# Attention A of a hybrid block: both products of a rotation in one VectorE instruction, their sum on GpSimd

## The chip, the cores and the metric

The kernel runs on one core of a Trainium2 chip. The metric is device time in microseconds (us) for one execution of the whole program. Engines are named as in the profile: PE is TensorE (PEld its weight loads), DVE is VectorE, ACT is ScalarE, POOL is GpSimd, SP is SyncE, which here issues DMAs.

## The reference, cut to what matters

The block computes, on x of shape (8, 512, 128), four residual stages: attention A, a mixture of experts, attention B, the same mixture again. Only attention A is touched. It is linear attention with a rotary embedding:

```python
x = x + attn_a(layernorm(x), W_qkv, W_out)

def attn_a(x, W_qkv, W_out):
    q, k, v = split_heads(x @ W_qkv)               # 16 heads of 8
    q = q * cos + rotate_half(q) * sin             # a rotation: two products and a sum
    k = k * cos + rotate_half(k) * sin
    q_feat = elu(q * SCALE) + 1
    k_feat = elu(k) + 1
    kv = einsum('bhtd,bhtv->bhdv', k_feat, v)
    denom = maximum(einsum('bhtd,bhd->bht', q_feat, k_feat.sum(2)), 1e-6)
    return merge_heads(einsum('bhtd,bhdv->bhtv', q_feat, kv) / denom) @ W_out
```

The mixture picks the top 2 of 8 experts for each token, sends tokens to their experts' pages, runs each page through its expert, and gathers the results; a shared expert runs beside it.

## The kernel before, in words

Everything is float32. Attention A goes through the 8 batches of 512 tokens one after the other, in steps 1 to 9 of a software pipeline (`A_STEPS`); step b works on batches b-1, b, b+1 and b+2 at once. Every engine runs its own written list of instructions in order, and semaphores tie the lists together; there is no scheduler. What an engine does in step b is in `a_vector_step`, `a_scalar_step`, `a_tensor_step` and the loop of `attn_a_pool`.

Weights with their halves turned are held beside the plain ones, so that PE delivers q and the turned q in PSUM banks 0 and 1 (`a_project_q`, L270 and L271), and k and the turned k in banks 2 and 3 (L275). A rotation (`a_rotate`) is then, on DVE, two products of 128x512 from a bank and a table (L340, twice) and their sum in SBUF (L342), which waits for both. The sum is read by ACT (`a_exponential`: Relu L418, Exp L420), and DVE joins the sum and the exponential into the feature (`a_feature`, L348). There is one rotation for q and one for k in each batch, 16 in all, named q(1), k(1), q(2) and so on below.

The steps that the prediction touches, in DVE's order in step b: the normalized x of batch b+1 (x_hat, L197); the block-diagonal k-v sums of batch b-1 (L316, L317); rotation k(b); the division for batch b-1 (L322, L324, L327), which reads the numerators that PE makes (L249); feature q(b) (L348); the statistics of batch b+2 (L180, L185, L187); feature k(b) (L348); in some steps the low part of an expert input (L1206); rotation q(b+1); the residual add of batch b-1 (L334); in steps 2 to 5 the statistics of the first expert stage (L1188 to L1193), whose reciprocal root POOL computes (f_rstd, L1015) before DVE goes on with L1199.

ACT copies, in order, v of a batch (L426) behind the exponential of q(b+1), then the turned x_hat (xT, L210), then (steps 3 to 6) the normalized rows L904, the exponential of k(b), L910, L913 and the attention output L413. PE turns x_hat (L204) only after the copy L426, then does the numerators L249, the projections of q, the turn of the expert rows (L732), the output (L259, L263), the projections of v and k (L275), the router logits (L743) and the k-v sums L242. From step 7 on DVE also routes the first half of the tokens (L1239 and on, behind ACT's L920); its last instruction, rows_of L1367, lets POOL send the tokens (L1033).

POOL's list in this stage is short: for each batch the reciprocal root (rstd, L191), f_rstd, one memset of zero rows (L451), which SP's last two stores of zeros wait for, and in steps 4 to 6 a few conversions (L460, L464, L466).

Of the kernel before, what the change touches and what calls it, by code (L numbers as in the profile page):

```python
# [17 lines left out]
ALU = mybir.AluOpType  # L18
# [3 lines left out]
B, T, D = 8, 512, 128  # L22
# [69 lines left out]
def build(nc, x_in, ins, out):  # L92

    ctx = ExitStack()
    with ctx:
        def sb(name, shape, dtype=F32):
            return ctx.enter_context(nc.sbuf_tensor(name, shape, dtype))

        def sem(name):
            return ctx.enter_context(nc.semaphore(name))  # L100

        psum = ctx.enter_context(nc.psum_tensor("psum", [128, 8, 512], F32))

        def bank(n, width=512):
            return psum[:, n, 0:width]
# [24 lines left out]
        def signals(engine, prefix, passed=1.0, **steps):  # L130


            made = [(sem(f"{prefix}_{name}"), k) for name, k in steps.items()]
            starts[engine] += [(s, int(k * passed)) for s, k in made if int(k * passed)]
            return [s for s, _ in made]
# [15 lines left out]
        den, rec = (ring_b[:, k * T:k * T + TT * H].rearrange("p (t h) -> p t h", t=TT) for k in (9, 10))  # L151
# [60 lines left out]
        def num_den(first_bank):  # L212
# [2 lines left out]


        a_q, a_vm, a_kv, a_sum, a_num, a_oT, a_y = signals("tensor", "a", q=1, vm=1, kv=1, sum=1, num=1, oT=1, y=1)
        a_prod, a_rope, a_feat, a_bd, a_den, a_rec, a_o, a_x = signals(
            "vector", "a", prod=4, rope=2, feat=2, bd=2, den=1, rec=1, o=1, x=1)
        a_below, a_exp, a_v, a_oTc = signals("scalar", "a", below=2, exp=2, v=1, oTc=1)  # L220
        na = Norm("a", a_kv, 1)
        q_prod = ring_a[:, 0:2 * T].rearrange("p (a n) -> p a n", a=2)
        k_prod = ring_a[:, 2 * T:4 * T].rearrange("p (a n) -> p a n", a=2)
# [13 lines left out]
        def a_sums(pe, b):  # L237

            pe.wait_ge(a_feat, 2 * b)
            pe.wait_ge(a_v, b)  # L240
            for t in range(TT):
                mm = nc.tensor.matmul(bank(5, D + 1), tiles(k_feat)[:, t, :], v_ones[:, (b - 1) % 2, t, :],  # L242
                                      start=t == 0, stop=t == TT - 1)
            mm.then_inc(a_sum, 1)

        def a_numerators(pe, b):
            pe.wait_ge(a_bd, 2 * b)
            for t in range(TT):
                mm = nc.tensor.matmul(num_den(5)[:, t, 0:D + H], tiles(q_feat)[:, t, :], kv_bd,  # L249
                                      start=True, stop=True)  # L250
            mm.then_inc(a_num, 1)

        def a_output(pe, b):
            pe.wait_ge(a_o, b)
            pe.wait_ge(na.xT_ready, min(b, B) + 1)
            if b <= B:
                pe.wait_ge(a_v, b + 1)
            for t in range(TT):
                mm = nc.tensor.transpose(tiles(bank(7))[:, t, :], o_tok[:, t, :], ident[:])  # L259
            mm.then_inc(a_oT, 1)  # L260
            pe.wait_ge(a_oTc, b)
            for t in range(TT):
                mm = nc.tensor.matmul(tiles(bank(5))[:, t, :], oT[:, t * 128:(t + 1) * 128], w["w_a"][:, 5 * D:6 * D],  # L263
                                      start=True, stop=True)
            mm.then_inc(a_y, 1)

        def a_project_q(pe, n):
            pe.wait_ge(na.xT_ready, n + 1)
            pe.wait_ge(a_prod, 4 * n - 2)
            nc.tensor.matmul(bank(0), w["w_a"][:, 0:D], xT[:], start=True, stop=True)  # L270
            nc.tensor.matmul(bank(1), w["w_a"][:, 3 * D:4 * D], xT[:], start=True, stop=True).then_inc(a_q, 1)  # L271

        def a_project_tokens(pe, n, weight):
            for t in range(TT):
                mm = nc.tensor.matmul(tiles(bank(n))[:, t, :], xT[:, t * 128:(t + 1) * 128], weight, start=True, stop=True)  # L275
            return mm

        def a_tensor_step(pe, b):
            if b <= B:
                pe.wait_ge(a_v, b)  # L280
                if b > 1:
                    pe.wait_ge(a_oTc, b - 1)
                a_project_tokens(pe, 7, w["w_a"][:, 2 * D:3 * D]).then_inc(a_vm, 1)
                pe.wait_ge(a_prod, 4 * b)
                a_project_tokens(pe, 2, w["w_a"][:, D:2 * D])
                a_project_tokens(pe, 3, w["w_a"][:, 4 * D:5 * D]).then_inc(a_kv, 1)
            if 1 <= b - AHEAD - 1 <= ffn_1.early:
                ffn_1.tensor_logits(pe, b - AHEAD - 1)
            if b > 1:
                pe.wait_ge(a_x, b - 1)  # L290
                a_sums(pe, b)
            if b < B:
                pe.wait_ge(a_v, b + 1)
                na.tensor_turn(pe, b + 1, 7)
            if b > 1:
                a_numerators(pe, b)
            if b == 8:
                ffn_1.tensor_ranks(pe, 0)
            if b < B:
                a_project_q(pe, b + 1)  # L300
            if 1 <= b - AHEAD <= ffn_1.early:
                ffn_1.turn(pe, b - AHEAD)
            if b > 1:
                a_output(pe, b)

        def attn_a_tensor(pe):
            na.tensor_turn(pe, 1, 7)
            a_project_q(pe, 1)
            for b in A_STEPS:
                a_tensor_step(pe, b)  # L310
# [25 lines left out]
        def a_rotate(v, b, n, prod, first_bank, table):  # L336

            v.wait_ge(a_feat, 2 * b + n - 1)
            for m in range(2):
                nc.vector.tensor_tensor(prod[:, m, :], bank(first_bank + m), table[:, m, :], ALU.mult).then_inc(a_prod, 1)  # L340
            v.wait_ge(a_prod, 4 * b + 2 * n + 2)
            nc.vector.tensor_tensor(prod[:, 0, :], prod[:, 0, :], prod[:, 1, :], ALU.add).then_inc(a_rope, 1)  # L342

        def a_feature(v, b, n, prod, e, feat):

# [4 lines left out]
        def a_rotate_q(v, n):  # L350
            v.wait_ge(a_q, n + 1)
            a_rotate(v, n, 0, q_prod, 0, rope_q)
# [5 lines left out]
        def a_vector_step(v, b):  # L358
# [6 lines left out]
            if b <= B:  # L365
                v.wait_ge(a_kv, b + 1)
                a_rotate(v, b, 1, k_prod, 2, rope_k)
# [80 lines left out]
        def attn_a_pool(p):  # L448

            na.pool_rstd(p, 1)  # L450
            nc.gpsimd.memset(x_res[:, B * TT * D:], 0.0).then_inc(set_zero, 1)  # L451
            na.pool_rstd(p, 2)
            for b in range(1, B + 1):
                if b + 2 <= B:
                    na.pool_rstd(p, b + 2)
                if 1 <= b - AHEAD + 1 <= ffn_1.early:
                    ffn_1.pool_rstd(p, b - AHEAD + 1)
                if b == 4:
                    p.wait_ge(loaded, 16 * len(rest_loads))
                    nc.gpsimd.tensor_copy(const["earlier"][:], earlier_room).then_inc(split_low, 1)  # L460
                if b in (5, 6):
                    g = b - 5
                    whole, high, low = w["w_expert"][:, g * INNER:(g + 1) * INNER], w_shared[:, g, 0, :], w_shared[:, g, 1, :]
                    nc.gpsimd.tensor_copy(high, whole).then_inc(split_high, 1)  # L464
                    p.wait_ge(split_high, g + 1)
                    nc.gpsimd.tensor_tensor(low, whole, high.bitcast(F32), ALU.subtract).then_inc(split_low, 1)  # L466
            sends = (0, 4, 8, 12, 14, 2 * ffn_1.tiles(0))
            for k in range(len(sends) - 1):
                ffn_1.send(p, 0, sends[k], sends[k + 1])
                if ffn_1.first_late + k <= B:  # L470
                    ffn_1.pool_rstd(p, ffn_1.first_late + k)
# [42 lines left out]
        table = sb("table", [1, 2, PAGES], I32)  # L514
# [1715 lines left out]
        @block.gpsimd  # L2230
        def _(p):
            start(p, "pool")
            nc.gpsimd.memset(neg_half[:], -0.5).then_inc(setup, 1)
            nc.gpsimd.memset(v_ones[:, :, :, D:D + 1], 1.0).then_inc(setup, 1)
            nc.gpsimd.memset(eps_once[:], EPS).then_inc(setup, 1)
            nc.gpsimd.memset(eps_twice[:], 2 * EPS).then_inc(setup, 1)
            p.wait_ge(setup, SETUP)
            attn_a_pool(p)
            ffn_1.pool(p)
            log_attn.pool(p)  # L2240
            ffn_2.pool(p)
# [72 lines left out]
```

## Time and profile before

| | us |
|---|---|
| median of 3 runs | 1077.15 |
| lowest and highest of them | 1073.49, 1079.67 |
| profiled execution: span from first to last instruction | 1063.2 |
| DVE busy | 739.8 (70%) |
| PE busy | 851.5 (80%) |
| POOL busy | 549.6 (52%) |
| ACT busy | 565.3 (53%) |

The profile is of one execution. It gives that execution's span and not its device time; the three timed runs are 10.3 to 16.5 us longer than the span, which is what lies around it. Attention A fills the stretch from about 16 to about 121 us of the span, and the sends of tokens to the experts start at its end. All moments below are microseconds from the start of the span. In rows of the timeline and of the waits, the bracket at a row's end is how long the engine was idle before the instruction, and what ended that idle time.

### The profile page before, as it was taken

How to read it: one execution, taken by the hardware profiler on the slowest of the kernel's cores; microseconds unless marked ns; L12 is line 12 of the kernel's file. 1: busy time of each engine (PE TensorE's matmuls, PEld its weight loads, DVE VectorE, ACT ScalarE, POOL GpSimd, SP SyncE). 2: the span in 40 equal slices, each digit the busy share in tenths (PEclk: the TensorE clock that was granted, in tenths of full speed). 3: DMA queues.
4: the chain of work that ended last, by engine and by line, in shares of the span. 5: the costliest groups of instructions: out<-in, count | busy, mean ns of one | idle time of the engine just before them, and what ended most of it. 6: DMA issues, size and time to landing. Idle time of an engine off the chain costs nothing.

```text
span 1063.2 us, 21402 instructions
## 1 busy us (share of the span) xinstructions
PE 851.5 (80%) x7419; PEld 570.4 (54%) x7419; DVE 739.8 (70%) x1570; ACT 565.3 (53%) x797; POOL 549.6 (52%) x758
## 2 busy tenths in 40 slices
PE   4777477899985768888878888889888767899890
PEld 3666466799972333333333333333444346799890
DVE  4988845465564569798878887788878835455574
ACT  2444152233345679787877888788763332233230
POOL 1111385880555655666533333333413787788784
PEclk9989678999996899999999999999877788999896
DMA  9970012133346756564736263632210021132434
GB/s 294 273 104 2 15 38 70 61 98 101 106 116 177 223 166 191 158 186 144 197 100 199 85 207 107 195 105 61 80 40 11 31 77 40 39 91 81 138 119 132
DMA packets 114120, 123.84 MB, mean 116 GB/s; under 512 B 13297, under 2 KB 76273, under 8 KB 113889
## 3 DMA queue, kind: packets, MB, share of 16 engines
q1 hardware_dynamic: 96224, 100.54, 33.9%
q0 software_dynamic: 8416, 17.29, 5.2%
q10 hardware_dynamic: 9376, 4.65, 1.5%
q8 instruction: 63, 1.03, 0.4%
q14 instruction: 41, 0.33, 0.1%
HBM read 59.71 MB, written 62.72 MB: 115 GB/s over the span
## 4 chain that ended last, share of the span: by engine, by line
PE 45%; DVE 18%; issue 14%; POOL 9%; DMA 6%; ACT 5%; SPq 3%; DVEq 0%; POOLq 0%; ACTq 0%
PE psum L1775 7%; PE psum L820 7%; PE psum L1727 5%; DVE ring_b L1993 4%; PE psum L1759 4%; PE psum L834 4%; POOL x_sorted L1033 3%; POOL y_token L1057 2%; PE psum L1793 2%; POOL pause_room L478 2%; PE psum L772 2%; PE psum L783 2%; DVE parts L2000 2%; PE psum L743 2%; SPq L2141 1%
## 5 line engine op out<-in xcount | busy, mean ns | idle before, releaser
L1993 DVE TENSOR_SCALAR ring_b<-psum 128x1024 int32<-128x1024 int32 x160 | 195.0, 1222 | 66.4 <-PE psum L1727 65.6
L1867 ACT ACTIVATE ring_a<-psum 128x1024 f32<-128x1024 f32 x160 | 163.1, 1024 | 82.7 <-PE psum L1727 79.1
L2104 POOL TENSOR_SCALAR_AFFINE_SELECT ring_b<-ring_b 128x512 f32<-128x512 f32 (+1 forms) x112 | 84.7, 770 | 213.6 <-ACT ring_b L1873 213.4
L1873 ACT ACTIVATE ring_b<-ring_b 128x1024 f32<-128x1024 f32 x160 | 168.4, 1053 | 41.5 <-DVE ring_b L1993 41.1
L1985 DVE TENSOR_SCALAR ring_a<-ring_a 128x1024 f32<-128x1024 f32 x160 | 120.9, 760 | 22.3 <-ACT ring_a L1867 22.3
L1727 PE MATMUL psum<-stacks 32*128 32x128 f32 (+3 forms) x1024 | 102.3, 384 | 41.2 <-DVE ring_b L1993 21.9
L1727 PEld LDWEIGHTS psum<-stacks 32*128 32x128 f32 x1024 | 58.8, 191 | 131.3 <-issue 74.8
L935 ACT ACTIVATE ring_b<-psum 128x512 f32<-128x512 f32 x72 | 42.6, 591 | 112.8 <-PE psum L820 79.3
L1775 PE MATMUL psum<-ring_b,values 128*32 128x256 f32 (+3 forms) x1024 | 89.9, 460 | 9.1 <-POOL ring_b L2104 5.6
L2104 POOL TENSOR_SCALAR_AFFINE_SELECT ring_a<-ring_a 128x512 f32<-128x512 f32 (+1 forms) x112 | 81.2, 738 | 27.0 <-DVE ring_a L1985 26.9
L1078 POOL DMA_INDIRECT r_rows<-y_sorted,rows_of x64 | 69.5, 1086 | 49.3 <-DMA y_sorted<-y_out 36.9
L834 PE MATMUL psum<-w_expert,ring_b 128*128 x568 | 85.7, 285 | 10.3 <-issue 4.1
L1431 DVE TENSOR_TENSOR ring_b<-psum,ring_b 128x512 f32<-128x512 f32 x72 | 49.2, 683 | 64.2 <-ACT ring_b L935 51.5
L1759 PE MATMUL psum<-ring_a,ones_s 128*32 128x256 f32 (+3 forms) x1024 | 89.7, 458 | 3.1 <-POOL ring_a L2104 2.1
L1775 PE MATMUL psum<-ring_b,ones_s 128*32 128x256 f32 (+3 forms) x1024 | 91.6, 466 | 0.0
L1033 POOL DMA_INDIRECT x_sorted<-r_rows,rows_of x64 | 63.5, 992 | 51.1 <-DVE rows_of L1367 34.2
L834 PEld LDWEIGHTS psum<-w_expert,ring_b 128*128 128x128 f32 x568 | 73.0, 194 | 17.7 <-issue 17.5
L1057 POOL DMA_INDIRECT y_token<-y_out,token_of x71 | 70.7, 995 | 22.2 <-POOL pause_room L478 18.0
L478 POOL MEMSET pause_room<- 128x256 f32 x220 | 75.8, 345 | 0.3
L820 PE MATMUL psum<-ring_a,ring_b 128*128 128x128 f32 x576 | 72.0, 280 | 3.6 <-issue 3.6
L1033 POOL DMA_INDIRECT x_marked<-r_rows,rows_of x64 | 63.1, 986 | 20.9 <-POOL pause_room L478 16.0
L820 PEld LDWEIGHTS psum<-ring_a,ring_b 128*128 128x128 f32 x576 | 69.0, 196 | 5.0 <-issue 5.0
(211 smaller groups left out, 1478.6 us busy)
## 6 DMA issues: line engine op xcount, KB each, us to landing
stack_q<-parts SPq DMA_DIRECT2D x32, 256.0 KB
stack_ky<-parts SPq DMA_DIRECT2D x32, 256.0 KB
stacks<-stack_q SPq DMA_DIRECT2D x64, 128.0 KB
stacks<-stack_ky SPq DMA_DIRECT2D x64, 128.0 KB
stack_k<-parts SPq DMA_DIRECT2D x32, 256.0 KB
stacks<-stack_k SPq DMA_DIRECT2D x64, 128.0 KB
stack_qr<-parts SPq DMA_DIRECT2D x32, 256.0 KB
stacks<-stack_qr SPq DMA_DIRECT2D x64, 128.0 KB
```

The costliest lines, as they stand in the source:

```text
L478: nc.gpsimd.memset(pause_room[:], 0.0).then_inc(paused, 1)
L820: mm = nc.tensor.matmul(bank(2 * (k % 2) + g)[:, at:at + 128], w_pages[i % 4][:, g * INNER + c * 128:g * INNER + (c + 1) * 128], x_turned[ ...
L834: mm = nc.tensor.matmul(tiles(bank(4))[:, i % 4, :], hidden[:, self.items.index(("pair", j)) % 8, at:at + 128], w["w_expert"][:, bass.ds(s ...
L1033: nc.gpsimd.indirect_dma_start(out=out, out_offset=bass.IndirectOffsetOnAxis(ap=rows_of[:, n, at + t:at + t + 1], axis=0), in_=row, in_off ...
L1727: mm = nc.tensor.matmul(bank(2 * pair + j % 2)[:, column:column + width], keys[rows, s, kb * 128:(kb + 1) * 128], queries[rows, s, q0:q0 + ...
L1759: mm = nc.tensor.matmul(psum[32 * j:32 * j + 32, 4, q0:q0 + width], ones_s[:, s, :], exps[:, n % RING, j, column:column + width], start=i ...
L1775: mm = nc.tensor.matmul(psum[32 * j:32 * j + 32, into, q0:q0 + width], weight, ring[:, m % RING, j, column:column + width], start=i == 0, ...
L1867: nc.scalar.activation(exps[:, n % RING, 2 * u:2 * u + 2, :], psum[:, first:first + 2, :], ACT.Exp, scale=SCALE).then_inc(self.exp, 1)
L1873: nc.scalar.activation(part, part, ACT.Ln, bias=1.0).then_inc(self.ln, 1)
L1985: nc.vector.tensor_scalar(part, part, CLIP_LO, CLIP_HI, ALU.max, ALU.min).then_inc(self.clip, 1)
L1993: nc.vector.tensor_scalar(ring[:, m % RING, HEADS_B[u][0]:HEADS_B[u][1] + 1, :].bitcast(I32), psum[:, first:first + 2, :].bitcast(I32), 0x ...
L2104: ins = nc.gpsimd.affine_select(out=part, in_=part, pattern=[[0, part.ap[1][1]], [1, 128]], compare_op=ALU.is_ge, fill=0.0, base=0, channe ...
```

## The change

A rotation becomes one DVE instruction: both products at once, 128x1024, over two neighbouring PSUM banks and the table's two halves. The sum moves to POOL, in a new function `a_add_turned`, and the semaphore `a_rope`, on which ACT waits, is now raised by POOL. The product semaphore counts one per rotation where it counted two, and PE's waits on it are halved to match. POOL's list gets the 16 sums: q(1) ahead of the memset, then in turn k(b) ahead of the reciprocal root of batch b+2, and q(b+1) behind it.

```diff
-            for m in range(2):
-                nc.vector.tensor_tensor(prod[:, m, :], bank(first_bank + m), table[:, m, :], ALU.mult).then_inc(a_prod, 1)
-            v.wait_ge(a_prod, 4 * b + 2 * n + 2)
-            nc.vector.tensor_tensor(prod[:, 0, :], prod[:, 0, :], prod[:, 1, :], ALU.add).then_inc(a_rope, 1)
+            nc.vector.tensor_tensor(prod, psum[:, first_bank:first_bank + 2, :], table, ALU.mult).then_inc(a_prod, 1)
+
+        def a_add_turned(p, b, n):
+
+            prod = (q_prod, k_prod)[n]
+            p.wait_ge(a_prod, 2 * b + n + 1)
+            nc.gpsimd.tensor_tensor(prod[:, 0, :], prod[:, 0, :], prod[:, 1, :], ALU.add).then_inc(a_rope, 1)
...
         def attn_a_pool(p):

             na.pool_rstd(p, 1)
+            a_add_turned(p, 1, 0)
             nc.gpsimd.memset(x_res[:, B * TT * D:], 0.0).then_inc(set_zero, 1)
             na.pool_rstd(p, 2)
             for b in range(1, B + 1):
+                a_add_turned(p, b, 1)
                 if b + 2 <= B:
                     na.pool_rstd(p, b + 2)
+                if b < B:
+                    a_add_turned(p, b + 1, 0)
                 if 1 <= b - AHEAD + 1 <= ffn_1.early:
                     ffn_1.pool_rstd(p, b - AHEAD + 1)
```

DVE's list at the end of step 2, from feature k(2) to the statistics of the expert stage, before:

```order
L348 SCALAR_TENSOR_TENSOR ring_a<-ring_a 128x512
L340 TENSOR_TENSOR ring_a<-psum,ring_b 128x512 x2
L342 TENSOR_TENSOR ring_a<-ring_a 128x512
L334 TENSOR_TENSOR x_res<-psum,x_res 128x512
L1188 BN_STATS f_stats<-x_res 128x6 x4
L1191 BN_AGGR f_mean_var<-f_stats 128x2 x4
```

The same place on DVE now (line numbers of the changed file):

```order
L352 SCALAR_TENSOR_TENSOR ring_a<-ring_a 128x512
L340 TENSOR_TENSOR ring_a<-psum,ring_b 128x1024
L335 TENSOR_TENSOR x_res<-psum,x_res 128x512
L1196 BN_STATS f_stats<-x_res 128x6 x4
L1199 BN_AGGR f_mean_var<-f_stats 128x2 x4
```

Three instructions of a rotation became one, and the residual add (L334, now L335) stands directly behind the products. POOL's list from its first reciprocal root to step 3, before:

```order
L191 TENSOR_TENSOR rstd<-var_eps,neg_half 128x4
L451 MEMSET x_res 128x1024
L191 TENSOR_TENSOR rstd<-var_eps,neg_half 128x4 x3
L1015 TENSOR_TENSOR f_rstd<-f_var_eps,neg_half 128x4
L191 TENSOR_TENSOR rstd<-var_eps,neg_half 128x4
```

The same place on POOL now; L346 is the sum of a rotation:

```order
L191 TENSOR_TENSOR rstd<-var_eps,neg_half 128x4
L346 TENSOR_TENSOR ring_a<-ring_a 128x512
L456 MEMSET x_res 128x1024
L191 TENSOR_TENSOR rstd<-var_eps,neg_half 128x4
L346 TENSOR_TENSOR ring_a<-ring_a 128x512
L191 TENSOR_TENSOR rstd<-var_eps,neg_half 128x4
L346 TENSOR_TENSOR ring_a<-ring_a 128x512 x2
L191 TENSOR_TENSOR rstd<-var_eps,neg_half 128x4
L346 TENSOR_TENSOR ring_a<-ring_a 128x512
L1023 TENSOR_TENSOR f_rstd<-f_var_eps,neg_half 128x4
```

The first sum, q(1), now stands ahead of the memset and of the second reciprocal root, both of which wait behind it; from there on k(b) stands ahead of the root of batch b+2, and q(b+1) behind it.

## Rows read from the trace of the kernel before

**Rows 1.** Window of attention A: us, busy us (count) of PE, PEld, DVE, ACT, POOL; PEclk, DMA share, GB/s.
```profile
16.00:121.00 105.00, 77.06 (x510) 63.56 (x508) 91.75 (x281) 41.75 (x79) 16.04 (x16) 0.93 0.56 129
```

**Rows 2.** Waits of DVE from 15 to 130 us: total us, times, longest us.
```profile
DVE ring_b L322 <- PE psum L249: 1.3, 3, 0.8
DVE stacks L1206 <- ACT stacks L913: 0.4, 1, 0.4
```

**Rows 3.** Timeline of POOL: the first send of tokens.
```profile
121.11 1.34 POOL L1033 DMA_INDIRECT x_sorted<-r_rows,rows_of  x1 [26.62 <-DVE rows_of L1367]
```

**Rows 4.** Timeline of DVE, rotation q(3) in step 2: start us, us, instruction.
```profile
36.47 1.28 DVE L340 TENSOR_TENSOR ring_a<-psum,ring_b 128x512 f32<-128x512 f32 x2
37.79 0.69 DVE L342 TENSOR_TENSOR ring_a<-ring_a 128x512 f32<-128x512 f32 x1
38.40 0.68 DVE L334 TENSOR_TENSOR x_res<-psum,x_res 128x512 f32<-128x512 f32 x1
```

**Rows 5.** Costliest groups of the page: busy us, mean ns, idle before.
```profile
L1993 DVE TENSOR_SCALAR ring_b<-psum 128x1024 int32<-128x1024 int32 x160 | 195.0, 1222 | 66.4 <-PE psum L1727 65.6
```

**Rows 6.** Groups of POOL by form: busy us, mean ns, idle before.
```profile
L466 POOL TENSOR_TENSOR w_shared<-w_expert,w_shared 128x256 fp32r<-128x256 f32 x2 | 1.5, 751 | 0.2
L451 POOL MEMSET x_res<- 128x1024 f32 x1 | 0.9, 941 | 0.0
L478 POOL MEMSET pause_room<- 128x256 f32 x220 | 75.8, 345 | 0.3
L191 POOL TENSOR_TENSOR rstd<-var_eps,neg_half 128x4 f32<-128x4 f32 x8 | 10.5, 1313 | 59.9 <-DVE var_eps L187 59.9
L1015 POOL TENSOR_TENSOR f_rstd<-f_var_eps,neg_half 128x4 f32<-128x4 f32 x16 | 16.3, 1020 | 34.9 <-DVE f_var_eps L1193 34.5
```

**Rows 7.** Timeline of DVE and POOL around rotation q(1).
```profile
16.19 1.29 DVE L340 TENSOR_TENSOR ring_a<-psum,ring_b 128x512 f32<-128x512 f32 x2 [8.38 <-issue]
19.83 1.01 POOL L191 TENSOR_TENSOR rstd<-var_eps,neg_half 128x4 f32<-128x4 f32 x1 [12.68 <-DVE var_eps L187]
```

**Rows 8.** Timeline of steps 1 and 2: rotation k(1), feature k(1), then the way to L322.
```profile
21.91 1.28 DVE L340 TENSOR_TENSOR ring_a<-psum,ring_b 128x512 f32<-128x512 f32 x2
26.13 0.69 DVE L348 SCALAR_TENSOR_TENSOR ring_a<-ring_a 128x512 f32<-128x512 f32 x1
29.98 0.57 ACT L426 COPY values<-psum 128x512 f32<-128x512 f32 x1
30.60 0.66 PE L204 MATMUL psum<-identity,x_hat 128*128 128x128 f32 x4 [1.64 <-ACT values L426]
32.27 0.23 DVE L322 TENSOR_SCALAR ring_b<-psum 128x64 f32<-128x64 f32 x1 [0.24 <-PE psum L249]
```

**Rows 9.** Timeline of step 3: numerators on PE, division on DVE, feature k(3).
```profile
43.49 1.15 PE L249 MATMUL psum<-ring_b,ring_a 128*128 128x144 f32 x8
45.10 0.22 DVE L322 TENSOR_SCALAR ring_b<-psum 128x64 f32<-128x64 f32 x1
48.68 0.69 DVE L348 SCALAR_TENSOR_TENSOR ring_a<-ring_a 128x512 f32<-128x512 f32 x1
```

**Rows 10.** Timeline of steps 4 and 6, where PE runs at half clock.
```profile
56.44 1.08 PE L204 MATMUL psum<-identity,x_hat 128*128 128x128 f32 x4 [2.32 <-issue]
57.32 2.13 PE L249 MATMUL psum<-ring_b,ring_a 128*128 128x144 f32 x8
98.42 0.29 DVE L316 TENSOR_TENSOR ring_b<-psum,same_head 128x128 f32<-128x128 f32 x1 [1.75 <-PE psum L242]
```

**Rows 11.** Window in step 4, columns as in rows 1.
```profile
58.00:60.00 2.00, 2.00 (x8) 1.58 (x7) 1.19 (x4) 2.00 (x6) 0.00 (x0) 0.50 1.27 198
```

**Rows 12.** Timeline of step 7: the routing's first instruction and what it waits for.
```profile
102.00 0.29 ACT L920 ACTIVATE ring_a<-ring_a 128x128 f32<-128x128 f32 x1
102.83 0.22 DVE L1239 TENSOR_SCALAR ring_a<-ring_a 128x128 f32<-128x128 f32 x1
```

**Rows 13.** Waits of PE from 15 to 130 us, columns as in rows 2.
```profile
PE psum L204 <- issue: 11.6, 5, 3.0
```

More of the change, by code:

```diff
@@ L217, in build @@
         a_q, a_vm, a_kv, a_sum, a_num, a_oT, a_y = signals("tensor", "a", q=1, vm=1, kv=1, sum=1, num=1, oT=1, y=1)
-        a_prod, a_rope, a_feat, a_bd, a_den, a_rec, a_o, a_x = signals(
-            "vector", "a", prod=4, rope=2, feat=2, bd=2, den=1, rec=1, o=1, x=1)
+        a_prod, a_feat, a_bd, a_den, a_rec, a_o, a_x = signals(
+            "vector", "a", prod=2, feat=2, bd=2, den=1, rec=1, o=1, x=1)
+        a_rope, = signals("pool", "a", rope=2)
         a_below, a_exp, a_v, a_oTc = signals("scalar", "a", below=2, exp=2, v=1, oTc=1)
@@ L268, in a_project_q @@
             pe.wait_ge(na.xT_ready, n + 1)
-            pe.wait_ge(a_prod, 4 * n - 2)
+            pe.wait_ge(a_prod, 2 * n - 1)
             nc.tensor.matmul(bank(0), w["w_a"][:, 0:D], xT[:], start=True, stop=True)
@@ L283, in a_tensor_step @@
                 a_project_tokens(pe, 7, w["w_a"][:, 2 * D:3 * D]).then_inc(a_vm, 1)
-                pe.wait_ge(a_prod, 4 * b)
+                pe.wait_ge(a_prod, 2 * b)
                 a_project_tokens(pe, 2, w["w_a"][:, D:2 * D])
```

## The prediction

> **What bounds the kernel now.** I read the window of the stage first. Over attention A, 16 to 121 us, DVE is busy 91.75 of 105 us, PE 77.06, ACT 41.75 and POOL only 16.04 [rows 1]. DVE sets the pace there and POOL has room. Next come DVE's waits: its list runs almost without a gap, and where it stops for another engine it is mostly for PE's numerators (L322), 1.3 us in three places, and 0.4 us once for ACT [rows 2]. Last is how the stage hands on: POOL's first send of tokens starts at 121.11, after 26.62 us idle, released by DVE's rows_of [rows 3]. What DVE gains before that moves the sends, and with them what follows; nothing behind the stage waits for a fixed moment.
>
> **What a rotation costs on DVE.** In step 2 the products of q(3) start at 36.47, the sum at 37.79 and the residual add at 38.40, so a rotation holds DVE for 1.93 us [rows 4]. One instruction over 1024 columns with a PSUM input takes 1.22 us [rows 5], and since DVE starts an instruction that has nothing to wait for about 0.08 before the one ahead has ended (37.79 + 0.69 = 38.48 against 38.40), the next begins after 1.14. That frees 0.79 us, and 16 rotations free 12.6 us at most. The trace has no product of this width with a second operand in SBUF. Its upper bound is the two products as they stand, 1.28 [rows 4], its lower bound 1.22; either end moves a rotation by under 0.1 us.
>
> **What the sum costs on POOL.** The trace has no 512-column sum there. The nearest row is the 256-column subtraction of two SBUF tensors, 0.751 us [rows 6]. Doubled it is 1.50, the upper end. The lower end is a one-pass write of 512 columns: memsets of 256 and 1024 columns take 0.345 and 0.941, so 0.78 ns for each column and 0.15 fixed, or 0.54. I take the subtraction's row with the fixed part counted once, 2 x 0.751 - 0.15 = 1.36, near the upper end because that row is the same kind of instruction. A hand-over between two engines takes about 0.05 (29.98 + 0.57 to 30.60) [rows 8]. So the sum is ready 1.22 + 0.05 + 1.36 = 2.63 after a rotation starts, where it was ready after 1.32 + 0.69 = 2.01: 0.62 later for ACT, though DVE is free earlier.
>
> The Trainium skill speaks against the move: its page GPSIMD Engine Reference, section "Performance versus the Vector engine", gives 4497 ns for a float32 add of 2048 columns, about twice VectorE's time, and advises VectorE for such work. A quarter of it would be an estimate of 1.12 us, 0.24 less than I take; the sum below would be some 0.7 us better by that page, and no run here shows it yet.
>
> POOL also meets DVE at SBUF. Its reciprocal root takes 1.313 on average at L191, where DVE's feature instruction with two SBUF inputs follows at once, and 1.020 for the same shape at L1015, where DVE waits for it [rows 6]: 0.3 to 0.4 lost when the two overlap. Only the sum of k(1) meets that feature instruction from its start (feature q(1) stands directly behind it); behind later products of k the division comes first, and the sums of q lie beside the residual add and the statistics.
>
> **Step by step.** Shifts are against the trace; minus is earlier.
>
> Rotation q(1): DVE is 0.79 ahead, but POOL now does the sum from 16.19 + 1.22 + 0.05 = 17.46 to 18.82, then the memset of 0.94, to 19.76, and only then the reciprocal root that DVE waits for; it started at 19.83 [rows 6, 7]. Gain 0. The memset releases SP's two stores of zeros; it is some 12 us later than now, but the first send, which needs those stores, is 100 us away.
>
> k(1): the rotation starts at 21.91, its sum is ready at 24.54, with 0.38 for the overlap 24.92. Relu and Exp take about 1.38 from there, so feature k(1) starts near 26.30 instead of 26.13 [rows 8]. Loss 0.17; the 0.79 is gone in that wait.
>
> q(2), k(2): ACT copies v behind the exponential of q(2), and PE turns x_hat only after that copy: it waits for it now already, 1.64 at 30.60 [rows 8]. By 0.17 and 0.62 this copy and all of PE's numerators come 0.79 later, and DVE's L322, which waits for them now already, starts at 33.06 instead of 32.27. Both savings go into that wait. q(3) gives 0.79 back: after five rotations the shift is 0.
>
> Step 3: k(3) is over 0.79 earlier, but PE's numerators end at 43.49 + 1.15 = 44.64 and L322 stood at 45.10 [rows 9], so 0.44 is gained before a wait appears. q(4) gives 0.79: -1.23. ACT's chain behind the exponential of k(3) is 0.13 late, hidden by the gap in which PE itself waits for the next x_hat. The same pair stands 0.57 apart in step 5 and 0.53 in step 8, so step 5 gives 0.55 + 0.79 = 1.34 and k(8) 0.51.
>
> Steps 4 and 6: PE ran at the lower of its two clock levels there (0.50 granted, 1.2 GHz) [rows 11], after idling 2.32 us in step 4 and 3.0 in step 6 [rows 10, 13], and the numerators took 2.13 instead of 1.15 [rows 9, 10]. DVE waited for PE in step 4, and in step 6 the delay reached L316 at 98.42, 1.75 late. If PE is as slow again, step 4 gives only q(5), 0.79, and step 6 nothing, since PE carries it up to L316.
>
> Step 7: the routing's first instruction at 102.83 needs ACT's L920, which stands behind the exponential of k(7) and ended at 102.29 [rows 12]. That is 0.62 later now, so 102.95: loss 0.12 instead of a gain of 0.79. q(8): -0.79.
>
> Sum with PE's clock as before: 0 - 1.23 - 0.79 - 1.34 - 0 - 0.67 - 0.51 = -4.5. Of 12.6 us freed, 8.1 turn into waits for PE and ACT.
>
> **PE's clock.** A DVE that is further ahead hands PE its x_hat sooner. Before step 4 x_hat comes 1.23 earlier, and PE's own work ends 0.13 later, so 2.32 us of idling shrink to about 1.0; before step 6 the 3.0 shrink by 1.34 and 0.13 to about 1.5. Without the half clock step 4 would gain 1.8 more (1.4 at L322 and the 0.4 at L1206), step 6 1.5 more (L316 at 96.9). Against it: PE has five such gaps, 11.6 us in all [rows 13], and the clock fell behind two of them only; the other three, 6.3 together, are about as long and two of them stay, while step 2's wait for the copy grows by 0.79. So a fall can come at another place. I count one of the two stretches as gone: -4.5 - 1.65 = -6.1. The profiled execution has a span of 1063.2 and the runs are 10.3 to 16.5 above it, so I take it for the median one: 1077.15 - 6.1 = 1071.0.
>
> **Rivals.** (a) PE's clock falls as often as before: -4.5, 1072.7. For it: the gaps that stay, in steps 2 and 3. Against: the shorter ones in steps 4 and 6.
> (b) Both stretches vanish and none comes: -4.5 - 1.8 - 1.5 = -7.8, 1069.4.
> (c) Nearly all is swallowed: the sum is at its upper end, 1.50, and PE's numerators and ACT's chain are late in every step, so that only two or three of the rotations q(3) to q(8) count, some 2 us: 1075. For it: the waits of rows 2 and 8 show how near PE and ACT are. Against: 0.44 to 0.55 of slack in three steps.
> (d) Slower: the sum on POOL takes far longer, because DVE and POOL read SBUF at once. Above 1.36 every further us costs 3 us (feature k(1), L322 in step 2, the routing in step 7). Feature k(3) stands at 48.68 [rows 9], and the sum would be late for it from about 2.4 us on, in four or five steps. At 3.5 us the loss is 3 x 2.14 + 4.5 x 1.1 = 11.4 against the 4.5: +6.9, 1084. It decides from a sum of about 2.6 us. For it: the 0.3 that the reciprocal root loses to DVE. Against: the subtraction kept to 0.751 with DVE busy beside it, and most of DVE's work there reads PSUM.
>
> On (d), the Trainium skill's page SBUF — State Buffer, section "Who interferes with whom", says that a VectorE instruction with two SBUF inputs and a GpSimd one that reads SBUF exclude each other for a whole instruction. By that rule k(1)'s sum would be held to the end of feature q(1), 0.55 instead of 0.38, and the total be 0.2 worse; the trace shows the smaller delay.
>
> **How the numbers follow.** Forecast (one stretch gone) 0.35; (a) 0.22; (b) 0.24; (c) 0.12; (d) 0.07. A measurement of this kernel tells about 0.5%, 5.4 us, from no change, so the border to faster is 1071.8. The runs themselves lie 6 us apart. Faster takes four fifths of (b), six tenths of the forecast and four tenths of (a): 0.50. Slower is (d), 0.07, and 0.43 lies between. The range reaches from (b) with the lower end of the sum's price, some 3 x 0.8 us better, and a run's scatter, 1064.5, to (c) with scatter, 1077.5; (d) is left out.
>
> **What would show it.** The page of the changed kernel should have a DVE product row of 128x1024, 16 times, near 1.22, and a POOL sum row, 16 times, near 1.36. The memset must lie between q(1)'s sum and the second reciprocal root, and that root must start near 19.8. L322 in step 2 must stand near 33. DVE's waits for PE's numerators must grow to 3 us or more, and the first send stand near 115 (one stretch gone), 113.3 (both) or 116.6 (none). I am wrong if the sum row is above 2 us, if DVE's feature rows wait for ACT in every step, or if the first send moves by 4 us or more and the time does not follow.

## The result, and the profile after

The changed kernel takes 1064.52 us (median of 20 runs, 1059.07 to 1069.85), the kernel before 1071.41 in 20 runs beside it (1067.45 to 1079.67): a ratio of 0.9928, 95% interval 0.9908 to 0.9947, so 0.72% faster. The prediction stood at 1071.0, worked out as 6.1 us (0.57%) from the 1077.15 of the first three runs. The relative gain lies inside the interval; the absolute time is 6.5 us off, of which 5.7 us are the base (1077.15 against 1071.41).

The stage runs from the first product of q(1) to the first send of tokens. The window of attention A in the changed kernel, columns as in [rows 1]:

```profile
16.00:116.00 100.00, 75.77 (x509) 62.64 (x508) 83.81 (x250) 41.74 (x79) 37.58 (x34) 0.95 0.59 135
```

POOL's work more than doubled (16.04 to 37.58 us), DVE's fell by 8 only, and PE's hardly moved. The products and the features on DVE, then the sums and the reciprocal roots on POOL, by group (busy us, mean ns, idle before), which answer to [rows 5, 6]:

```profile
L340 DVE TENSOR_TENSOR ring_a<-psum,ring_b 128x1024 f32<-128x1024 f32 x16 | 19.5, 1217 | 8.7 <-issue 8.5 <-PE psum L272 0.2
L352 DVE SCALAR_TENSOR_TENSOR ring_a<-ring_a 128x512 f32<-128x512 f32 x16 | 11.0, 686 | 0.9 <-ACT ring_a L424 0.9
```

```profile
L346 POOL TENSOR_TENSOR ring_a<-ring_a 128x512 f32<-128x512 f32 x16 | 20.7, 1295 | 45.0 <-DVE ring_a L340 45.0
L191 POOL TENSOR_TENSOR rstd<-var_eps,neg_half 128x4 f32<-128x4 f32 x8 | 10.1, 1262 | 20.8 <-DVE var_eps L187 20.7
```

The product costs the 1.22 us of its lower bound, the sum 1.295 on average (1.27 in most places) where 1.36 was taken. The estimate of 1.12, a quarter of a figure of the Trainium skill's page GPSIMD Engine Reference, section "Performance versus the Vector engine", is 0.15 below the 1.27. Against the advice of that page of the Trainium skill, the move to POOL paid here (0.9953 for the moved sum alone, below).

DVE's waits from 15 to 116 us, columns as in [rows 2]; L323 was L322, L317 was L316:

```profile
DVE f_nbias L1207 <- POOL f_rstd L1023: 4.5, 4, 1.1
DVE ring_b L323 <- PE psum L250: 4.0, 6, 1.4
DVE ring_b L317 <- PE psum L243: 1.4, 2, 1.0
DVE ring_a L352 <- ACT ring_a L424: 0.9, 1, 0.9
DVE ring_a L1247 <- ACT ring_a L928: 0.6, 1, 0.6
```

Waits for PE's numerators grew from 1.3 to 4.0 us, and two waits for ACT that did not exist are there. The 4.0 hold two stretches of PE at its lower clock; in the last execution below, which lacks one of them, they are 1.9. The first send answers to [rows 3]:

```profile
115.71 1.34 POOL L1041 DMA_INDIRECT x_sorted<-r_rows,rows_of  x1 [6.87 <-DVE rows_of L1375]
```

The stage went from 121.11 - 16.19 = 104.92 to 115.71 - 15.98 = 99.73 us: 5.2 shorter. Steps 1 and 2 in order of time (start us, us, instruction), beside [rows 7, 8]:

```profile
17.29 1.27 POOL L346 TENSOR_TENSOR ring_a<-ring_a 128x512 f32<-128x512 f32 x1 [10.95 <-DVE ring_a L340]
18.49 0.95 POOL L456 MEMSET x_res<- 128x1024 f32 x1
18.58 0.89 DVE L187 TENSOR_SCALAR var_eps<-mean_var 128x4 f32<-128x4 f32 x1
19.55 1.03 POOL L191 TENSOR_TENSOR rstd<-var_eps,neg_half 128x4 f32<-128x4 f32 x1
22.94 1.65 POOL L346 TENSOR_TENSOR ring_a<-ring_a 128x512 f32<-128x512 f32 x1 [2.36 <-DVE ring_a L340]
25.95 0.69 DVE L352 SCALAR_TENSOR_TENSOR ring_a<-ring_a 128x512 f32<-128x512 f32 x1 [0.94 <-ACT ring_a L424]
28.00 2.06 DVE L197 TENSOR_SCALAR x_hat<-x_res,mean_var,rstd 128x128 f32<-128x128 f32 x4
28.16 1.30 POOL L346 TENSOR_TENSOR ring_a<-ring_a 128x512 f32<-128x512 f32 x1 [2.06 <-DVE ring_a L340]
32.99 0.23 DVE L323 TENSOR_SCALAR ring_b<-psum 128x64 f32<-128x64 f32 x1 [1.00 <-PE psum L250]
```

The reader is to see the queue on POOL in the first four: the memset follows the sum at once and ends at 19.44, var_eps ends at 19.47, and the root starts at 19.55, 0.28 earlier than before, of which 0.21 is the whole stage's earlier start. The sum of k(1) takes 1.65 beside the feature of q(1), which reads SBUF from 22.78 to 23.46; no other sum takes more than 1.30. The feature of k(1) waits 0.94 for ACT behind it.

### The profile page after: what moved, and what is told of

The parts are those of the page before. It is cut to its first block, busy times and chain, and to the rows that moved or that the text cites. A ratio compares the mean times of both kernels' runs of the same rounds, so it can differ in the third digit from the quotient of the medians.

```text
span 1061.8 us, 21386 instructions
## 1 busy us (share of the span) xinstructions
PE 855.8 (81%) x7419; PEld 571.3 (54%) x7419; DVE 732.6 (69%) x1538; ACT 566.2 (53%) x797; POOL 569.9 (54%) x774
## 3 DMA queue, kind: packets, MB, share of 16 engines
q8 instruction: 63, 1.03, 0.4%
## 4 chain that ended last, share of the span: by engine, by line
PE 41%; DVE 17%; issue 14%; POOL 13%; ACT 6%; DMA 5%; SPq 2%; POOLq 0%; DVEq 0%; ACTq 0%
PE psum L1783 7%; PE psum L1735 6%; DVE ring_b L2001 5%; PE psum L1767 5%; PE psum L828 4%; POOL y_token L1065 4%; POOL pause_room L486 3%; POOL x_sorted L1041 3%; PE psum L1801 2%; PE psum L842 2%; PE psum L780 2%; DVE parts L2008 2%; PE psum L791 2%; PE psum L751 2%; PE psum L1816 1%
## 5 line engine op out<-in xcount | busy, mean ns | idle before, releaser
L1767 PE MATMUL psum<-ring_a,ones_s 128*32 128x256 f32 (+3 forms) x1024 | 93.2, 474 | 2.5 <-POOL ring_a L2112 1.5
```

The lines of the kernel that those rows point to most:

```text
L1767: mm = nc.tensor.matmul(psum[32 * j:32 * j + 32, 4, q0:q0 + width], ones_s[:, s, :], exps[:, n % RING, j, column:column + width], start=i ...
```

## The experiments

Each ratio is against the kernel before, run on the same chip in the same batch. "Stage" is the first product to the first send; "tail" is the end of the span less the start of the first send.

Theory 1 in the expectations is the prediction's own account: DVE's freed time moves the first send, less what turns into waits for PE and ACT, and the time follows. The main rivals are that the gain comes from only one of the two edits, that it is lost or made behind the first send, and that PE's clock, not the moved work, makes the difference.

**The changed kernel again**, unaltered.

> The changed kernel once more, to see a second profile of it beside new runs of the kernel before. Theory 1 (VectorE's freed time, less the waits it turns into, is the gain): first send of tokens between 114 and 117.5 us (115.7 in the first profile), time 0.5 to 0.95% under the kernel before. Theory 2 (the gain is the luck of TensorE's clock, which falls in other places): the first send scatters by more than 3 us between the two profiles, in step with the count of half-clock stretches.

1068.39 us against 1073.76, 0.9939 [0.9915, 0.9962]. Stage 99.53, tail 949.8. The gain holds, at 0.61%, and is not to be told from 0.72%.

**One part each.** With only the merged product, all sums go back to DVE:

```diff
+        on_vector = {(b, n) for b in range(1, B + 1) for n in range(2)}
 ...
+            if (b, n) in on_vector:
+                v.wait_ge(a_prod, 2 * b + n + 1)
+                nc.vector.tensor_tensor(prod[:, 0, :], prod[:, 0, :], prod[:, 1, :], ALU.add).then_inc(a_rope_v, 1)
```

> One product instruction for each rotation, the sums stay on VectorE. Theory 1: the product takes 1.22 and the sum starts at 1.24 instead of 1.32, so a rotation holds VectorE for 1.85 instead of 1.93; 16 x 0.08 = 1.3 us at most, first send at 119.5 to 121 with the clock as before, time 0 to 0.15% under before, inside the noise. Rival (the wide product over two banks is itself most of the gain): first send under 118 and time 0.4% or more under before.

1074.32 us, 0.9996 [0.9970, 1.0023]; stage 104.08. With only the sum moved, the two products stay apart, and the counts of `a_prod` are those of the kernel before (shown against the changed kernel):

```diff
-            nc.vector.tensor_tensor(prod, psum[:, first_bank:first_bank + 2, :], table, ALU.mult).then_inc(a_prod, 1)
+            for m in range(2):
+                nc.vector.tensor_tensor(prod[:, m, :], bank(first_bank + m), table[:, m, :], ALU.mult).then_inc(a_prod, 1)
```

> Two products as before, the sums on GpSimd in the changed kernel's places. Theory 1: a rotation holds VectorE for 1.20, and the sum is ready 0.06 later than in the changed kernel; first send 0.3 to 1.5 us later than there (116 to 117.2), time 0.5 to 0.7% under before. Rival (wide product is most of the gain): first send above 119, time less than 0.3% under.

1069.69 us, 0.9953 [0.9934, 0.9973]; stage 100.16. Most of the gain is the moved sum. The merged product frees 0.06 us in each rotation (at q(3) a rotation holds DVE for 1.87 us instead of 1.93 with the sum on DVE, 1.14 instead of 1.20 without it) and gives no gain that the time can show by itself.

**The memset first, and two sums back on DVE.** The first moves POOL's memset ahead of the sum of q(1); the second adds to that the sums of k(1) and q(2) on DVE, where feature and x_hat met them.

```diff
 na.pool_rstd(p, 1)
-a_add_turned(p, 1, 0)
 nc.gpsimd.memset(x_res[:, B * TT * D:], 0.0).then_inc(set_zero, 1)
+a_add_turned(p, 1, 0)
```

```diff
+        on_vector = {(1, 1), (2, 0)}
```

> The changed kernel with one line moved: the memset stands ahead of the first sum again. From the first product to the first send the kernel before takes 104.9 us and the changed one 99.5 to 99.7. Theory 1: VectorE's var_eps no longer meets the memset and the second reciprocal root starts 0.75 earlier; all that follows keeps this, 98.7 to 99.0 to the first send, time 0.65 to 0.8% under before. Rival (step 2's wait for TensorE swallows it): 99.5.

> The changed kernel with GpSimd's memset ahead of the first sum again, and the sums of k(1) and q(2) back on VectorE. Theory 1 (the first five rotations gain nothing because the memset, the wait of feature k(1) and the copy of v behind the exponential of q(2) take it): second reciprocal root near 18.8 instead of 19.55, L322's place in step 2 near 31.2 instead of 33.0, first send 1.5 to 2.3 us earlier than in the changed kernel with the same clock (113.4 to 114.2), time 0.85 to 0.95% under before. Rival (TensorE carries these steps anyway): the second reciprocal root moves, but step 2's division stays within 0.5 us of 33.0 and the first send does not move.

> The mixed version once more (memset ahead of the first sum, the sums of k(1) and q(2) on DVE, the other 14 on POOL), timed in more runs. Theory 1 (the time follows the first send of tokens, and the version's stage of 97.75 us is 1.3 shorter than the mean 99.06 of three looks at the changed kernel): a ratio near 0.993, 0.991 to 0.995, not to be told from the changed kernel by time; stage 97.75 within 0.5 if the lower clock falls at the same places, up to 1.7 shorter or longer if it does not. Rival (the ratio 0.990 of the first look holds): the version gains 4 us on the changed kernel, by something behind the first send, and the tail from there to the end is shorter than 946.

The memset first alone: 1067.09, 0.9952 [0.9930, 0.9975], stage 98.59. Mixed: 1064.44, 0.9903 [0.9872, 0.9933], stage 97.75; again: 1064.94, 0.9922 [0.9891, 0.9953], stage 95.90. With the memset first the second reciprocal root starts 2.85 us after the first product, against 3.57 in the changed kernel, as expected. The stage is 0.5 us below the mean of the changed kernel and inside the spread of its executions (97.93 to 99.73, below), so that the root's lead reaches the first send is not shown. The mixed version has the shortest stages of those that compute everything (99.06 is the mean of the changed kernel), but its times cannot be told from those of the changed kernel, and the 4 us of the rival are not confirmed. The two mixed executions differ by 1.85 us with the same instructions. Nor does the lead last: the second set of rows is written 161.1 and 161.5 us after the first product, and 159.7 to 161.9 in the changed kernel. What holds the second set there was not tried.

**ACT's order in step 7**, on top of the mixed version: the routing's exponential ahead of that of k(7).

```diff
+            if b == 7:
+                ffn_1.scalar_exp(a, 0)
             if b <= B:
                 a_exponential(a, b, 1)
-            if b == 7:
-                ffn_1.scalar_exp(a, 0)
```

> The mixed kernel (memset first, sums of k(1) and q(2) on VectorE) with one more move: in step 7 ScalarE takes the routing's exponential ahead of the exponential of k(7). Theory 1: the routing's first instruction no longer waits 0.56 us for ScalarE, so 0.5 to 0.6 less than the mixed kernel's 97.75 us from the first product to the first send (97.2); time 0.9 to 1.1% under before. Rival (another wait follows, for TensorE's output of batch 7 or the residual add): the wait is gone and the first send stays at 97.75.

1062.96 us, 0.9938 [0.9912, 0.9965], stage 97.81. The routing no longer waits for ACT (0.6 before), but a wait of 1.25 for the numerators of step 8 came, where PE had fallen to its lower clock; the stage is as long as that of the mixed version.

**The price of a later sum.** POOL does every sum twice, first into scratch:

```diff
+            nc.gpsimd.tensor_tensor(scratch[:], prod[:, 0, :], prod[:, 1, :], ALU.add).then_inc(a_half, 1)
+            p.wait_ge(a_half, 2 * (b - 1) + n + 1)
```

> The changed kernel with every sum taken twice on GpSimd, once into a scratch tile and then for good, so that the result comes 1.3 us later and GpSimd is busy 21 us more. Theory 1: a later sum costs at four places only, one for one: the second reciprocal root behind the memset, feature k(1), step 2's division, the routing in step 7; 4 x 1.3 = 5.2, so 104 to 106 us to the first send, no gain over before (time within 0.2% of it). Rival (GpSimd's idle time hides the sum, its length does not matter): within 1.5 us of the changed kernel's 99.6.

1080.93 us, 1.0086 [1.0058, 1.0113]: slower than before. The stage is 112.78 us, where 104 to 106 were expected. Its groups on DVE (features, x_hat, the statistics of the expert layer) and its longest wait for POOL:

```profile
L355 DVE SCALAR_TENSOR_TENSOR ring_a<-ring_a 128x512 f32<-128x512 f32 x16 | 15.0, 938 | 1.3 <-ACT ring_a L427 1.3
L197 DVE TENSOR_SCALAR x_hat<-x_res,mean_var,rstd 128x128 f32<-128x128 f32 x28 | 12.6, 509 | 3.1 <-POOL rstd L191 3.1
L1204 DVE TENSOR_SCALAR f_var_eps<-f_mean_var 128x4 f32<-128x4 f32 x4 | 3.2, 800 | 0.1
```

A sum of 2.6 us instead of 1.3 doesn't only make ACT and PE late: DVE's own instructions stretch beside it. The features take 938 ns instead of 686.

**The sums left out.** This bounds what the sum's own time costs.

```diff
-            a.wait_ge(a_rope, 2 * b + n + 1)
+            a.wait_ge(a_prod, 2 * b + n + 1)
 ...
-                a_add_turned(p, b, 1)
```

> The changed kernel with all 16 sums left out: ScalarE and the features read the first product alone (that part of the computation is missing). It is the most that any place for the sum could give. Theory 1: 0.75 at the memset, 0.9 at feature k(1), 1.0 at step 2's division, 0.6 at the routing and 0.4 where the sum of q(8) meets VectorE, so 95.5 to 97 us to the first send and about 1.1% under before. Rival (the sums' place costs nothing): 99 to 100 us, 0.6 to 0.7% under before.

1060.85 us, 0.9896 [0.9859, 0.9934]; stage 94.69. Against the mean stage of the changed kernel (99.06, below) the sums on POOL still cost 4.4 us, in waits and in sharing. This is one execution, and PE's clock did not fall in its steps 3 and 6, so a part of the 4.4 is the clock; against the execution of 97.93, in which it fell in step 3 alone of these two, it is 3.2.

**The kernel before and the changed one, profiled more often**, both unaltered.

> The kernel before, unchanged, timed against itself. Theory 1 (the one profiled execution of before that the prediction rests on was a quick one behind attention A, and the stage itself was typical): the stage from the first product to the first send is again 104.9 us within 0.5, the tail from the first send to the end is longer than its 942.1, 944 to 953, and the span stands 2 us below the run's time, not 10 to 16. Rival (that execution was typical, and the changed code makes the tail longer): tail 942 again within 1.5. The ratio must hold 1 within 0.3% by both.

> A second look at the same unchanged kernel. Theory 1: stage 104.9 within 0.5, with two stretches at the lower clock in it, at the same places (steps 4 and 6) or others; tail 944 to 953. Rival: tail 942 within 1.5.

> The changed kernel, a third look. Theory 1: stage 99.6 within 0.5 (99.73 and 99.53 before) with the lower clock in three stretches near steps 1, 3 and 6, as in the two looks before, so these places belong to the order of the work; tail 944 to 953. Rival (the places are chance): the stretches stand elsewhere and the stage differs by over 1 us.

Before against itself: 1073.33 to 1073.01, 1.0 [0.9974, 1.0026]. Span and mean granted clock in the execution on which the prediction rests, then in the two new ones:

```profile
core 0: 1063.2 us, clock 0.923
```

```profile
core 0: 1072.1 us, clock 0.912
```

```profile
core 0: 1070.7 us, clock 0.913
```

The two new executions took 1073.89 and 1072.42 us: a run's time is its span plus 1.7 to 1.8. By that the first execution took about 1065.0 us, less than any timed run of that kernel (the fastest is 1066.05). Where it was fast is seen in the windows from 121 to 816 us, of the first execution and of a new one:

```profile
121.00:816.00 695.00, 577.33 (x5469) 341.06 (x5469) 500.72 (x914) 448.63 (x598) 342.86 (x452) 0.94 0.43 123
```

```profile
121.00:816.00 695.00, 580.32 (x5423) 341.87 (x5425) 493.01 (x902) 446.78 (x596) 341.29 (x450) 0.92 0.43 123
```

It had a granted clock of 0.94 there against 0.92, and got through more instructions on every engine. The stage is not where it was fast (104.24 stands 0.2 outside the expected half microsecond):

| kernel | stage, us | tail, us |
|---|---|---|
| before, three executions | 104.92, 104.24, 104.92 (mean 104.69) | 942.1, 951.2, 949.2 |
| changed, three executions | 99.73, 99.53, 97.93 (mean 99.06) | 946.1, 949.8, 948.2 |

The stage shifts by 5.6 us in the mean. The tails scatter by 9 us in the same code and show no side. The last stage misses the expected 99.6 by 1.7, and the places of the lower clock were not all the same, so there the rival holds in part. Step 6 of the first changed execution, then of that last one:

```profile
81.10 0.94 PE L204 MATMUL psum<-identity,x_hat 128*128 128x128 f32 x4 [1.61 <-issue]
81.83 2.13 PE L250 MATMUL psum<-ring_b,ring_a 128*128 128x144 f32 x8
83.99 0.23 DVE L323 TENSOR_SCALAR ring_b<-psum 128x64 f32<-128x64 f32 x1 [1.42 <-PE psum L250]
93.85 0.29 DVE L317 TENSOR_TENSOR ring_b<-psum,same_head 128x128 f32<-128x128 f32 x1 [1.01 <-PE psum L243]
```

```profile
81.00 0.63 PE L204 MATMUL psum<-identity,x_hat 128*128 128x128 f32 x4 [1.61 <-issue]
81.46 1.15 PE L250 MATMUL psum<-ring_b,ring_a 128*128 128x144 f32 x8
82.65 0.23 DVE L323 TENSOR_SCALAR ring_b<-psum 128x64 f32<-128x64 f32 x1 [0.18 <-PE psum L250]
92.21 0.29 DVE L317 TENSOR_TENSOR ring_b<-psum,same_head 128x128 f32<-128x128 f32 x1 [0.71 <-PE psum L243]
```

The numerators take 2.13 us at the lower clock and 1.15 without it; L317 then stands 1.64 earlier by the clock of the trace, 1.80 counted from each first product.

## Why the prediction was right in most of its steps and wrong in its base

Shifts are against [rows 3 to 12] and the other rows of before, counted from the first product: 0.21 is taken off for the earlier start of the first changed execution, 0.05 for that of the last.

| step | predicted, us | first execution | last execution |
|---|---|---|---|
| 1 and 2, to x_hat(4) | 0 | +0.14 | -0.13 |
| 3 | -1.23 | -0.45 | -0.45 |
| 4 | -0.79, or -2.6 without the lower clock | -2.72 | -2.72 |
| 5 | -1.34 | -1.31 | -1.31 |
| 6, to L316 (now L317) | 0, or -1.5 without the lower clock | -0.02 | -1.55 |
| 7, routing's first instruction | +0.12 | +0.06 | +0.06 |
| 7, q(8) | -0.79 | -0.78 | -0.78 |
| 8, to L317, then k(8) | 0, -0.51 | +0.37, -0.49 | +0.37, -0.49 |
| sum | -4.5, -6.1 or -7.8 | -5.2 | -7.0 |

**The step that failed** is "so I take it for the median one: 1077.15 - 6.1 = 1071.0". A run of these two kernels stands 1.7 to 1.8 us above its own span, not 10 to 16, so what the three runs had on top was not something that lies around a span, and a span of 1063.2 was no median execution. And 1077.15 was the median of three runs of a kernel whose later batches give 1071.4 to 1073.9. The same 6.1 from the 1071.41 of the longer comparison is 1065.3, 0.8 above what was measured. The relative gain came out well, in part because misses offset one another (steps 3, 4 and 8 below); the base was taken from three runs that contradicted the profile, and the contradiction was smoothed over.

**What bounds.** One reading of the rows was incomplete: DVE did not wait mostly for PE's numerators. The two longest groups of its waits for another engine were, before,

```profile
DVE f_nbias L1199 <- POOL f_rstd L1015: 4.5, 4, 1.1
DVE ring_b L316 <- PE psum L242: 1.8, 1, 1.8
```

and the 4.5 us for f_rstd are there after the change too; nothing tried here shortens them. DVE set the pace, and what it gained moved the first send and the time with it. In the part runs the stage is shorter by 0.6 (product only), 4.5 (sum only), 5.6 (both) and 10.0 us (no sums) against the mean 104.69, and the time by 0.0%, 0.5%, 0.6 to 0.7% and 1.0%: in the same order, and the stage's share of 1072 us lies in each interval, but for the first comparison of the changed kernel, where 0.9948 stands just above 0.9947. Each part run is one execution, and PE's clock fell at other places in each, while two executions of one kernel differ here by up to 1.85 us in the stage, so the parts are no more exact than that. The 12.6 us of DVE that were freed became 5.6.

**Steps 1 and 2** went as written: the root behind the memset at 19.55 (19.8 expected), the k(1) sum lengthened by the 0.38 that was taken from the reciprocal root [rows 6], and L323 of step 2 at 32.99 (33.06 expected). The feature of k(1) came at 25.95 instead of 26.30, since that sum's own price was 0.1 lower and the start 0.2 earlier. That L323 stands on its forecast all the same is in part chance. PE's clock fell in step 1 too, in all three changed executions, and no term of the forecast held that; the product of q(2) waited for PE there, and lost most of what the feature had won:

```profile
24.00:26.00 2.00, 2.00 (x4) 0.90 (x3) 0.85 (x8) 1.26 (x2) 1.51 (x2) 0.50 1.09 442
26.86 1.23 DVE L340 TENSOR_TENSOR ring_a<-psum,ring_b 128x1024 f32<-128x1024 f32 x1 [0.22 <-PE psum L272]
```

**Step 3** is the term that was mis-sized, by 0.78. PE's clock fell there, as the forecast allowed ("a fall can come at another place") but priced nowhere. Numerators and division of step 3 in the first changed execution, then the same in step 4:

```profile
42.96 0.63 PE L204 MATMUL psum<-identity,x_hat 128*128 128x128 f32 x4 [2.31 <-issue]
43.42 1.83 PE L250 MATMUL psum<-ring_b,ring_a 128*128 128x144 f32 x8
45.29 0.22 DVE L323 TENSOR_SCALAR ring_b<-psum 128x64 f32<-128x64 f32 x1 [0.96 <-PE psum L250]
55.93 0.63 PE L204 MATMUL psum<-identity,x_hat 128*128 128x128 f32 x4 [0.24 <-issue]
56.40 1.15 PE L250 MATMUL psum<-ring_b,ring_a 128*128 128x144 f32 x8
57.58 0.23 DVE L323 TENSOR_SCALAR ring_b<-psum 128x64 f32<-128x64 f32 x1 [0.18 <-PE psum L250]
```

In step 3 the numerators [rows 9] went from 1.15 to 1.83 and DVE waits 0.96. In the last execution the fall came a little later: the numerators took 1.27, and DVE waited 0.55 for ACT's stacks behind PE instead. The step lost the same 0.78 in both. Runs in which the clock did not fall in step 3 show that the fall is the cause: with the memset first the step gives -1.22, in the second mixed execution -1.21, the -1.23 of the forecast.

**PE's clock.** Step 4's stretch at 0.50 [rows 10, 11] is gone in all three changed executions, with the gap ahead of it down from 2.32 to 0.24 us: the -2.72 is the -2.6 of the forecast without it. Step 6's is gone in one of three, and the -1.55 is its -1.5. So the forecast's "one of the two" was right for two executions, and rival (b), less the fall in step 3, for the third. The gap ahead of step 4 was forecast at about 1.0; the fall in step 3 made PE late and the gap shorter still. Where step 3 had no fall, the gap is 1.03 with the memset first and 1.04 in the second mixed execution, and step 4 has no fall there either. Rival (a) is out for step 4. The three other gaps of before are not "about as long", as the forecast has it: they are 2.38, 2.73 and 1.19 us, and in the changed executions the clock fell behind the first two, in steps 1 and 3, and not behind the third. Whether step 6 falls is not set by the order of the work: PE idles 1.61 us ahead of x_hat in both executions, behind the same matmuls, and runs on at 0.50 in one and at 1.00 in the other. The rows, at 82 to 84 us (first and last execution):

```profile
82.00:84.00 2.00, 2.00 (x10) 2.00 (x9) 0.58 (x3) 1.93 (x5) 1.27 (x1) 0.50 0.00 0
```

```profile
82.00:84.00 2.00, 2.00 (x9) 1.16 (x9) 1.75 (x5) 2.00 (x6) 1.27 (x1) 1.00 0.00 0
```

The kernel before has the same looseness: steps 4 and 6 in two of its executions, steps 1, 3 and 5 in the other, with a stage of 104.24. The gain is not only the luck of the clock: with three falls as well, in steps 1, 3 and 6, the changed kernel's stage is 99.73 and 99.53, 4.5 to 4.7 us less.

**Steps 7 and 8.** The routing's wait for ACT is as forecast, +0.06 for +0.12. Behind it one row that no step named (first execution):

```profile
98.00 0.29 ACT L928 ACTIVATE ring_a<-ring_a 128x128 f32<-128x128 f32 x1
98.32 0.23 DVE L1247 TENSOR_SCALAR ring_a<-ring_a 128x128 f32<-128x128 f32 x1 [0.56 <-ACT ring_a L928]
103.30 1.27 POOL L346 TENSOR_TENSOR ring_a<-ring_a 128x512 f32<-128x512 f32 x1 [6.54 <-DVE ring_a L340]
104.05 0.67 DVE L1273 TENSOR_TENSOR ring_a<-ring_a 128x128 f32<-128x128 f32 x1
```

L1273, which was L1265, reads two SBUF tensors while the sum of q(8) runs, and takes 0.67 us where it took 0.29 in the kernel before:

```profile
L1265 DVE TENSOR_TENSOR ring_a<-ring_a 128x128 f32<-128x128 f32 x1 | 0.3, 291 | 0.0
```

That is 0.38 on the path. The Trainium skill's page SBUF — State Buffer, section "Who interferes with whom", which the prediction used against k(1) alone, bears on this pair too; by its rule L1273 would be held until the sum ends, 103.30 + 1.27 - 104.05 = 0.52, and the row shows 0.38, as large as k(1)'s.

**Rivals (c) and (d).** (c), nearly all swallowed, fell: steps 4, 5 and 7 kept their size. (d) did not happen, since the sum takes 1.3 us, but its arithmetic was too mild. With the pair of sums at 2.65 us its own rule (3 us for each us above 1.36, 4.5 more above 2.4) gives 3.9 + 1.1 = 5.0; measured were 112.78 - 99.06 = 13.7. DVE's stretching beside POOL was left out: features 15.0 - 11.0 = 4.0 us, x_hat 12.6 - 10.3 = 2.3, f_var_eps 3.2 - 0.7 = 2.5, each against the changed kernel. With the 5.0 that is 13.8. That these simply add up is worked out and not shown: the stretching was not tried alone, and the routing's L1278 (1.3 us instead of 0.3) and PE's clock, which fell at other places, are in neither sum. On a straight line between the two stages (-5.6 at 1.3 us, +8.1 at 2.65) the change would break even near 1.85 us, not 2.6; no run lies between.

## What to carry to other kernels

Before a profiled span is set against a handful of timed runs, ask whether the two can be the same kernel in the same pace: a gap of 1% between them is a base error as large as the effect. When work moves to a slower neighbour, price three things apart: what the engine at the front is freed of, the later hand-over at each place where someone already waits, and each instruction that will run beside the moved one. The freed 12.6 us here were worth 5.6; the moved sum alone brought 4.5 of them, and of the merged instruction by itself the time shows nothing.

## What the runs showed of the hardware that was not expected

- Some DVE instructions that read SBUF only slow down beside POOL's sum or memset: x_hat of four pieces from 1.11 to 2.06 us (28.00) and 2.32 (90.52), var_eps from 0.17 to 0.89 beside a memset that reads nothing (18.58). With the sum of q(2) back on DVE, x_hat at that place takes 1.11 again, and with the memset moved var_eps takes 0.17. Others keep their time: the statistics L180 beside the sum of k(1) take 0.87, and the reduction L1271 beside the sum of q(8) 0.28. Rows of the kernel before, of the changed one and of the mixed version, in this order:

```profile
28.66 1.11 DVE L197 TENSOR_SCALAR x_hat<-x_res,mean_var,rstd 128x128 f32<-128x128 f32 x4
23.38 0.87 DVE L180 BATCH_NORM_STATS2 stats<-x_res 128x6 f32<-128x128 f32 x4
28.08 1.11 DVE L197 TENSOR_SCALAR x_hat<-x_res,mean_var,rstd 128x128 f32<-128x128 f32 x4
```

  Of the roughly 3 us lost so in the stage, L1273's 0.38 stood on the path: x_hat(3) and x_hat(8) are followed by waits for PE, and var_eps ended 0.03 behind the memset, so it held the root back by 0.1 at most.
- A float32 add of two 512-column tensors takes POOL 1.27 us in most places and 1.65 beside a DVE instruction with two SBUF inputs (the feature of q(1)).
- With the same idling ahead of it (1.61 us) and the same work, PE's clock fell in step 6 of one execution and not of another; the stages of the two, about 99 us, differ by 1.8.
